# Sharing the left-over pairs of a three-layer interaction network across all chunks

## The diff under test

The 12 left-over pairs of layer 0 become the squares of the fields 0 to 11. Their products for all chunks are made once, at the start, on 96 partitions (12 fields x 8) by one multiplication, one rounding and one subtraction; high and low parts are stored to memory, and each chunk from 1 on loads its 3 x 12 rows into a tile of its own, kind R, of which TensorE does the one matmul. So the seventh tile needs no product, rounding or subtraction in a chunk any more. In the chunks 1 to 14 one more couple of layer 2 is split in place of exact, and some kinds are exchanged: in every such chunk 14 couples are S and 5 are D. Before, an even chunk had 14 S besides the left-over tile and 4 D, an odd one 13 S and 5 D. The kinds of chunk 0 and the layers 1 and 2 of the last chunk stay.

```diff
-E, S, D = "E", "S", "D"
-KINDS = ("DSES", "SDESSDSSES", "SSDSSESESS")
-KINDS_ODD = ("DSES", "SDSSESSDES", "SDSSESDESS")
-KINDS_LAST = ("SDES", "SDSSSSSDES", "DSESESDSSD")
+E, S, D, R = "E", "S", "D", "R"
+KINDS = ("DSER", "SSDSESDSES", "SSDSSESDSS")
+KINDS_ODD = ("DSER", "SDSSSESDES", "SSDSSEDSSS")
+KINDS_LAST = ("SDER", "SDSSSSSDES", "DSESESDSSD")
 KINDS_FIRST = ("EEEE", "EEEEEEESEE", "EESEESESES")
...
-FIELD_CUTS = (0, 3, 5, 1 + TILES0)
+FIELD_CUTS = (0, 3, 5, TILES0)
+REST_ROWS = REST * 8
...
+            def store_rest():
+                sp.wait_ge(rest_hi_ready, 1)
+                sp.dma_start(rest_hi, rest_hi_made.bitcast(fp32)).then_inc(rest_stored, 16)
+                sp.wait_ge(rest_lo_ready, 1)
+                sp.dma_start(rest_lo, rest_lo_made.bitcast(fp32)).then_inc(rest_stored, 16)
+
+            def load_rest(c):
+                if c == 1:
+                    sp.wait_ge(rest_cleared, 1)
+                    sp.wait_ge(rest_stored, 2 * 16)
+                else:
+                    sp.wait_ge(rest_used, c - 1)
+                j, half = divmod(c, 2)
+                for first, part in ((0, rest_lo), (BLOCK, rest_hi), (2 * BLOCK, rest_hi)):
+                    rows = part.rearrange("(f j) t x -> j f (t x)", j=8)[j, :, half * COLS:(half + 1) * COLS]
+                    sp.dma_start(rest_tile[first:first + REST, :].bitcast(fp32), rows).then_inc(rest_loaded, 16)
...
             load_fields(0, 2)
+            sp.dma_start(w_exact[0][0:ROWS_REST, TILES0 - 1, :], w0_rest).then_inc(w0_rest_loaded, 16)
+            sp.dma_start(rest_fields, x_rest).then_inc(rest_fields_loaded, 16)
             load_early(0)
...
             load_fields(1, 2)
+            store_rest()
             for p in range(QUADS):
                 load_weights(2, p)
+            load_rest(1)
             for c in range(LAST):
                 for q in range(2):
                     load_spread(c + 1, q)
                 if c + 2 < CHUNKS:
-                    wait_multiplied(sp, 0, c + 1, COUPLES[0] - 1)
+                    wait_multiplied(sp, 0, c + 1, COUPLES[0] - 2)
                     for p in range(3):
                         load_fields(c + 2, p)
-                for q in range(2, QUADS):
+                load_spread(c + 1, 2)
+                if c + 2 < CHUNKS:
+                    load_rest(c + 2)
+                for q in range(3, QUADS):
                     load_spread(c + 1, q)
...
+            def multiply_rest():
+                dve.wait_ge(rest_fields_loaded, 16)
+                nc.vector.tensor_tensor(rest_raw, rest_fields, rest_fields, ALU.mult).then_inc(rest_raw_ready, 1)
...
             multiply(0, 1, range(EARLY))
+            multiply_rest()
             for c in range(CHUNKS):
...
+            def split_rest_lo():
+                pool.wait_ge(rest_hi_ready, 1)
+                nc.gpsimd.tensor_tensor(rest_lo_made, rest_raw, rest_hi_made.bitcast(fp32),
+                                        ALU.subtract).then_inc(rest_lo_ready, 1)
+
+            split_rest_lo()
             for layer, c, k in LOW:
...
+                    elif what == "rest":
+                        pe.wait_ge(rest_loaded, 3 * 16 * c)
...
+                    if what == "rest":
+                        passes += [(w_hi[0][:, len(SPLIT_TILES[0]) - 1, :], rest_tile, ROWS_REST)]
+                        tiles = 0
...
             spread_maps1(0)
+            act.wait_ge(rest_raw_ready, 1)
+            nc.scalar.activation(rest_hi_made, rest_raw, ACT.Copy).then_inc(rest_hi_ready, 1)
```

More of the change, by code:

```diff
@@ L48, in split_of @@
 def split_of(layer, c, couples=None):
-    return [k for k in (couples or range(COUPLES[layer])) if kinds(layer, c)[k] != E]
+    return [k for k in (couples or range(COUPLES[layer])) if kinds(layer, c)[k] in S + D]
 def tiles_of(layer, wanted):
     return [t for t in range(LAYER_TILES[layer]) if any(kinds(layer, c)[t // 2] in wanted for c in (0, 1, 2, 3, LAST))]
-SPLIT_TILES = [tiles_of(n, S + D) for n in range(3)]
+SPLIT_TILES = [tiles_of(n, S + D + R) for n in range(3)]
 assert SPLIT_TILES[0][:-1] == list(range(len(SPLIT_TILES[0]) - 1)) and SPLIT_TILES[0][-1] == TILES0 - 1
-assert all(k[0][-1] != E for k in (KINDS, KINDS_ODD, KINDS_LAST)) and KINDS_FIRST[0] == E * COUPLES[0]
+assert all(k[0][-1] == R for k in (KINDS, KINDS_ODD, KINDS_LAST)) and KINDS_FIRST[0] == E * COUPLES[0]
 assert all(k[n][-1] != E for k in (KINDS, KINDS_ODD, KINDS_LAST) for n in (1, 2))
@@ L70 @@
 SPREAD_RING = 7
-W0_CUTS = (0, 2, TILES0)
+W0_CUTS = (0, 2, TILES0 - 1)
 W0_PARTS = 2
@@ L90 @@
 assert SUM_DIRECT_AT <= SUM_LAST_AT <= KEPT and MAPS1_AT <= KEPT and FINISH_AT <= MAPS1_AT
-FIELD_CUTS = (0, 3, 5, 1 + TILES0)
+FIELD_CUTS = (0, 3, 5, TILES0)
+REST_ROWS = REST * 8
+REST_RAW = (2, 3)
 def segments():
@@ L120, in schedules @@
             kind = kinds(layer, c)[k]
-            todo.append(("exact" if kind == E else "hi", layer, c, k))
-            if kind != E:
+            todo.append(({E: "exact", R: "rest"}.get(kind, "hi"), layer, c, k))
+            if kind in S + D:
                 pending.append((at + LO_LAGS[layer], layer, c, k))
@@ L204, in pair_places @@
     for field in range(REST):
-        partner = taken[field].pop()
+        partner = taken[field].pop(0)
+        assert partner == field
         for first in range(0, 3 * BLOCK, BLOCK):
@@ L212, in pair_places, with cin_kernel @@
     return left, right, used
-def cin_kernel(nc, x_fields, x_spread, w0, w1, w2, b, out):
+def cin_kernel(nc, x_fields, x_rest, x_spread, w0, w0_rest, w1, w2, b, rest_lo, rest_hi, out):
     fp32 = mybir.dt.float32
@@ L236, in cin_kernel @@
         bias = sb("bias", [128, 3])
-        fields = sb("fields", [128, 1 + TILES0, COLS])
+        fields = sb("fields", [128, TILES0, COLS])
+        rest_tile = sb("rest_tile", [ROWS_REST, COLS], fp32r)
         field_copies = fields[:, 0, :]
@@ L248, in cin_kernel @@
         sums = sb("sums", [128, 2, 2 * STORED * EXAMPLES])
-        w0_staged = raw[:, :, :, :].rearrange("p r t c -> p (r t c)")[:, 0:2 * TILES0 * OUT].rearrange(
+        w0_staged = raw[:, :, :, :].rearrange("p r t c -> p (r t c)")[:, 0:2 * (TILES0 - 1) * OUT].rearrange(
             "p (t h s) -> p t h s", h=2, s=OUT)
+        rest_fields, rest_raw = [raw[0:REST_ROWS, place, :, :] for place in REST_RAW]
+        rest_hi_made = hi[0:REST_ROWS, HI_RING - 1, :, :]
+        rest_lo_made = lo[0:REST_ROWS, LO_RING - 1, :, :]
         z = [pb(f"z{n}", [128, COLS]) for n in range(3)]
@@ L259, in cin_kernel @@
         w0_loaded = [sem(f"w0_loaded{p}") for p in range(W0_PARTS)]
+        w0_rest_loaded = sem("w0_rest_loaded")
+        rest_fields_loaded = sem("rest_fields_loaded")
+        rest_raw_ready = sem("rest_raw_ready")
+        rest_hi_ready = sem("rest_hi_ready")
+        rest_lo_ready = sem("rest_lo_ready")
+        rest_stored = sem("rest_stored")
+        rest_cleared = sem("rest_cleared")
+        rest_loaded = sem("rest_loaded")
+        rest_used = sem("rest_used")
         warm_ready = sem("warm_ready")
@@ L295, in wait_contracted @@
                 engine.wait_ge(exact_used, PLACE[E][layer, c, k] + 1)
+            elif what == "rest":
+                engine.wait_ge(rest_used, c)
             else:
@@ L309, in tiles_in, with wait_rest_made @@
             return min(2, LAYER_TILES[layer] - 2 * k)
[L311 to L316, removed]
+        def wait_rest_made(engine, place, ring):
+            if place == ring - 1:
+                engine.wait_ge(rest_stored, 2 * 16)
         def low_part(layer, c, k):
-            if rest(layer, k):
-                return hi[low_rows(layer, k), PLACE["SD"][layer, c, k] % HI_RING, 0:1, :]
             return lo[:, USED[layer, c, k] % LO_RING, :, :]
@@ L412, in multiply @@
             def multiply(layer, c, couples):
+                couples = [k for k in couples if kinds(layer, c)[k] != R]
                 for k in couples:
@@ L417, in multiply @@
                     if layer == 0:
-                        rows = ROWS_REST if k == COUPLES[0] - 1 else 128
+                        rest = k == COUPLES[0] - 1
+                        rows = REST if rest else 128
                         ahead = c == 1 and k < EARLY
@@ L424, in multiply @@
                         by = early[:, 0, :] if ahead else copies if c else field_copies
-                        by_field = (early if ahead else fields)[0:rows, 1 + 2 * k:1 + 2 * k + tiles, :]
+                        first = 0 if rest else 1 + 2 * k
+                        by_field = (early if ahead else fields)[0:rows, first:first + tiles, :]
                     else:
@@ L439, in multiply @@
                             dve.wait_ge(s_lo_ready, S_LOW[COUPLE[S][count - RAW_RING]] + 1)
+                        elif count == REST_RAW[1]:
+                            dve.wait_ge(rest_lo_ready, 1)
                         products, ready = raw[0:rows, count % RAW_RING, 0:tiles, :], raw_ready
@@ L458, in split_lo @@
                 wait_low_free(dve, count)
```

(57 more changed lines are left out.)

## The program it belongs to

```python
x0 = xk = inputs                       # (512, 39, 16)
for idx, (W, b) in enumerate(params):  # W: (39, maps, 128), maps = 39, 64, 64
    z = jnp.einsum('bhd,bkd,hks->bsd', x0, xk, W) + b[None, :, None]
    z = jax.nn.relu(z)
    if idx != 2:
        xk = z[:, :64, :]
        direct.append(z[:, 64:, :])
    else:
        direct.append(z)
return jnp.sum(jnp.concatenate(direct, axis=1), axis=-1)
```

## Where the time went without the edit

| what | value |
|---|---|
| time, median of 3 (lowest, highest) | 558.72 us (558.68, 558.73) |
| profiled execution: its time, its span | 558.81 us, 557.0 us |
| PE busy (TensorE) | 550.5 us, 99% |
| DVE busy (VectorE) | 527.8 us, 95% |
| POOL busy (GpSimd) | 519.1 us, 93% |
| ACT busy (ScalarE) | 381.9 us, 69% |
| granted TensorE clock | 1.00 |
| chain of waits, last long piece | PE, 71.97 to 553.56 us, 1825 instructions |
| DMA | 122.18 MB, 219 GB/s over the span |

### Profiler output for the unedited kernel

The page is one execution under the profiler, slowest core; times in us unless marked ns, Lnnn a source line. Parts: engine busy times, 40 slices in busy tenths (PEclk is TensorE's granted clock), DMA queues, the critical chain, the costliest instruction groups (busy, mean ns, idle before and its releaser), DMA issues.

```text
span 557.0 us, 6221 instructions
## 1 busy us (share of the span) xinstructions
PE 550.5 (99%) x2016; PEld 378.4 (68%) x2016; DVE 527.8 (95%) x490; ACT 381.9 (69%) x430; POOL 519.1 (93%) x236
## 2 busy tenths in 40 slices
PE   8999999999999999999999999999999999999997
PEld 3446667777677767777777767767677777777765
DVE  4679999999999999999999999999999999999976
ACT  1357676867768687686767768677766867767654
POOL 0359999999999999999999999999999999999995
PEclk9999999999999999999999999999999999999999
DMA  8997481845838185492826749185482836746000
GB/s 332 416 409 323 149 350 54 303 202 198 331 114 331 84 304 234 155 374 79 334 118 230 298 151 351 47 298 220 172 358 75 307 146 238 300 131 227 21 2 9
DMA packets 21633, 122.18 MB, mean 219 GB/s; under 512 B 2528, under 2 KB 3552, under 8 KB 11360
## 3 DMA queue, kind: packets, MB, share of 16 engines
q1 hardware_dynamic: 21312, 121.51, 57.2%
q10 hardware_dynamic: 288, 0.26, 0.2%
HBM read 121.24 MB, written 0.52 MB: 219 GB/s over the span
## 4 chain that ended last, share of the span: by engine, by line
PE 91%; POOL 3%; issue 2%; DMA 1%; DVE 1%; ACT 1%; SPq 0%
PE z L632 91%; POOL lo L536 3%; DMA fields<-x_fields 1%; DVE exact L445 1%; POOL w_lo L552 0%; ACT maps L696 0%; DVE raw L445 0%; ACT hi L677 0%; ACT final L717 0%; DVE sums L474 0%; SPq L381 0%; SPq L352 0%
## 5 line engine op out<-in xcount | busy, mean ns | idle before, releaser
L536 POOL TENSOR_TENSOR lo<-raw,hi 128x1024 fp32r<-128x1024 f32 x206 | 487.9, 2401 | 8.8 <-ACT hi L677 6.6
L677 ACT ACTIVATE hi<-raw 128x1024 fp32r<-128x1024 f32 (+1 forms) x221 | 225.7, 1031 | 121.7 <-DVE raw L445 110.9
L445 DVE TENSOR_TENSOR raw<-spread,maps 128x1024 f32<-128x1024 f32 x192 | 228.4, 1210 | 3.2 <-ACT maps L696 1.7
L632 PE MATMUL z<-hi,w_hi 128*128 128x512 f32 (+1 forms) x563 | 227.8, 409 | 0.0
L632 PE MATMUL z<-hi,w_lo 128*128 128x512 f32 x517 | 203.9, 394 | 0.0
L632 PE MATMUL z<-lo,w_hi 128*128 128x512 f32 x548 | 192.0, 440 | 0.2 <-POOL lo L536 0.2
L632 PE MATMUL z<-exact,w_exact 128*128 128x512 f32 (+1 forms) x378 | 176.5, 594 | 1.3 <-issue 0.8
L632 PEld LDWEIGHTS z<-lo,w_hi 128*128 128x128 f32 x548 | 102.5, 188 | 50.6 <-issue 28.9
L632 PEld LDWEIGHTS z<-hi,w_hi 128*128 128x128 f32 (+1 forms) x563 | 105.7, 188 | 32.5 <-issue 6.7
L632 PEld LDWEIGHTS z<-exact,w_exact 128*128 128x128 f32 (+1 forms) x378 | 70.7, 189 | 63.2 <-issue 51.6
L632 PEld LDWEIGHTS z<-hi,w_lo 128*128 128x128 f32 x517 | 96.9, 188 | 23.8 <-issue 0.7
(11 more groups left out here) (22 smaller groups left out, 76.8 us busy)
## 6 DMA issues: line engine op xcount, KB each, us to landing
spread<-x_spread SPq DMA_DIRECT2D x80, 1024.0 KB, 8.3
fields<-x_fields SPq DMA_DIRECT2D x31, 768.0 KB, 6.9
fields<-x_fields SPq DMA_DIRECT2D x15, 512.0 KB, 5.5
w_exact<-w SPq DMA_DIRECT2D x10, 256.0 KB, 14.6
spread<-x_fields SPq DMA_DIRECT2D x1, 768.0 KB, 10.1
raw<-w SPq DMA_DIRECT2D x1, 640.0 KB, 6.7
spread<-x_fields SPq DMA_DIRECT2D x1, 512.0 KB, 10.7
out<-sums SPq DMA_DIRECT2D x8, 64.0 KB, 7.9
```

The costliest lines, as they stand in the source:

```text
L445: nc.vector.tensor_tensor(products, by_field, by[0:rows, :].unsqueeze(1).to_broadcast([rows, tiles, COLS]), ALU.mult).then_inc(ready, 1)
L536: nc.gpsimd.tensor_tensor(low_part(layer, c, k), raw[low_rows(layer, k), PLACE[S][layer, c, k] % RAW_RING, 0:tiles_in(layer, k), :], hi[lo ...
L632: mm = nc.tensor.matmul(z_of(layer, c)[:, :], w[0:rows, :], part[0:rows, :], start=(step == FIRST_STEP[layer, c] and p == 0), stop=(step = ...
L677: nc.scalar.activation(hi[0:rows, count % HI_RING, 0:tiles, :], products, ACT.Copy).then_inc(hi_ready, 1)
```

## A guess before measuring

TensorE was taken to set the pace, with GpSimd and VectorE close behind. The gain was 4.5 - 1.2 - 0.3 = 3.0 us, giving 555.7 us, between 553.9 and 558.2 us.

## On the chip

Run time stayed within half a per cent, up by 0.15%.

The changed kernel takes 559.48 us (22 runs, 559.05 to 561.75), the kernel before 558.79 us (22 runs): a ratio of 1.0015, 95% interval [1.0009, 1.0021]. So it is slower by 0.15%, 0.7 us, where 3.0 us less had been forecast; 559.48 us lies outside the range given.

What follows compares the result with a forecast made beforehand.

Steps and rivals of the forecast that it cites:

- TensorE's saving: Chunks 1 to 14: one exact couple (1.72 us) becomes a split one (1.40 us), 0.32 us a chunk, 4.5 us in all.
- The deduction: 1.2 us taken off the gain for TensorE waiting on low parts, as GpSimd is left with almost no slack.
- GpSimd and VectorE nearly full: Busy 93% and 95% of the span; the moved work was to shrink GpSimd by 2.5 us and VectorE by 1.6 us.
- The feared outcome: Odd chunks, each 1.11 us longer on GpSimd, outrun the rings; TensorE waits 7.8 us, kernel 562.0 us; chance of slower 0.09.
- 0.3 us for the start: Start: making the squares falls mostly in waiting time, added load nearly offset by shorter first-layer loads; 0.3 us taken off.

## Review

### Why the prediction was wrong

It forecast 555.7 us, 3.0 us less than before, and the kernel became 0.7 us slower. The saving of the steady chunks came close to the forecast; the start was mis-sized by more than ten times.

- **TensorE's saving.** One exact couple fewer in each of 14 chunks was put at 0.32 us each, 4.5 us, and 1.2 us were taken off for waiting on GpSimd. From chunk 3 to chunk 13 the changed kernel needs 331.53 us where the kernel before needed 334.57: 0.30 us a chunk. With nothing made at the start, the 12 left-over pairs left out and all else as changed, the kernel took 555.08 us, 3.7 us under the kernel before, where 3.3 us had been forecast without the cost of the start; part of the rest is that this run loads fewer bytes ahead of layer 1, which begins at 16.68 us instead of 17.48. With the shared squares alone and the couples left exact it took 561.97 us, so the extra couple brings 2.5 us. From the end of chunk 0 to the end of the last chunk the changed kernel wins 2.85 us, where 3.3 us had been forecast. The deduction was therefore somewhat small: from 110 us on TensorE's weight loads waited 2.6 us for GpSimd's low parts, against 0.9 us before. In direction and size this step held.
- **GpSimd and VectorE nearly full.** The forecast said that they would shrink along with TensorE and that GpSimd would be left with almost no slack. They did not shrink: with the work of the start GpSimd was busy for 519.3 us (519.1 before) and VectorE for 530.5 (527.8), while TensorE went from 550.5 to 548.3. The slack was judged rightly: GpSimd ran 188 subtractions of 2.367 us without a pause, 33.1 us a chunk, which is TensorE's pace too. The feared outcome, odd chunks with 14 subtractions falling behind on GpSimd, did not come: the 331.53 us are 33.15 us for odd and even chunks on average, with GpSimd's 33.1 inside it.
- **The step that failed: 0.3 us for the start.** The prediction held that making the squares falls into time that the engines spend waiting, and that the added load is nearly offset by shorter ones. Taking the making away brought 559.48 down to 555.08 us: it costs 4.4 us, and this is the main cause of the outcome. The 0.3 us were meant with the shorter loads of the first layer counted in; so counted, the sharing alone cost 561.97 - 558.79 = 3.2 us. A gain of 3.7 us without the making, less 4.4 us for it, is the 0.7 us by which the kernel became slower.
- **Where the 4.4 us lie: the load, 1.8 us.** Without the 384 KB load of the fields to be squared the kernel took 557.65 us. By bytes the trade was nearly even, but this load goes to 96 partitions, and while it was in the queue, from 8 to 12 us, the DMA engines moved 308 GB/s where they moved 427 before and 401 without it (290 to 308 in the four kernels with the load, 401 to 427 in the three without, with the engines fully busy in all). Everything behind it comes later, and VectorE stands waiting for those loads at the start: layer 1 began at 18.83 us instead of 17.48. The Trainium skill's page "SBUF — State Buffer" (section "Door 1: The DMA port swizzle") maps partitions 0 to 63 to the eight even ports and 64 to 127 to the eight odd ones, so that 96 partitions give an even port twice the bytes of an odd one. As an estimate by that map, the load takes as long as one to 128 partitions, 512 KB, which is 1.2 us at 427 GB/s. The lower rate agrees in direction, but 1.2 us is less than the 1.83 us measured, and no run here tried another shape; so why the rate fell stays open.
- **Where they lie: at 55 to 64 us, 2.6 us.** The run without the load still took 557.65 - 555.08 = 2.57 us more than the run without the making, and two delays of VectorE remain in it. First, the last load of repeated fields for chunk 1 comes 0.73 to 0.81 us late. Two stores of 384 KB stand ahead of it, and the left-over rows of chunk 1 can be loaded only when these have landed, so nothing new is put into the changed kernel's queue from 27.6 to 35.2 us. Second, the small subtraction for layer 2's weights (64 x 128) takes 2.0 to 2.1 us instead of 0.62, until the GpSimd instruction beside it has ended. The first brings about the second: in the two runs GpSimd is at the same place (its seven subtractions start at 45.46 and 45.48 us), but VectorE comes at 60.04 instead of 59.24 us, misses the end of one GpSimd instruction at 59.7 us and waits out the next one, to 62.0 us. That is 0.80 us for coming later and 1.50 us for the longer instruction, and chunk 0 ends 2.31 us later (74.87 against 72.56 us). With the small subtraction given to GpSimd, and load and stores as changed, the kernel took 556.78 us, 2.7 us less than the changed kernel.
- **Why the small subtraction waits.** The Trainium skill's page "SBUF — State Buffer" (section "Who interferes with whom") says that a VectorE instruction with two SBUF inputs contends with a GpSimd instruction that reads SBUF, and that whichever comes second is blocked. The trace agrees: in all six kernels where VectorE does it, this subtraction, whose inputs are both in SBUF, ended 0.15 to 0.16 us after the GpSimd instruction it met (64.01 after 63.86 us in the changed kernel). VectorE's 128 x 1024 products with the maps or copies and its low parts, which read one input from PSUM (the memory that TensorE writes), kept to 1.21 to 1.23 us beside the same stream.
- **What stays open.** Whether the late load is due to the 768 KB of the stores or to the stop of the queue. The DMA engines stayed busy through most of the stop (share 0.99 to 1.05 from 28 to 36 us), and by bytes the stores are an estimated 1.9 us at 418 GB/s. The run that moved the load of the rows behind two others does not tell, as it ended at 563.14 us because TensorE then waited for these rows. No run removed the late load alone.
- **Why nothing was won back.** Prediction and trace agree that TensorE and GpSimd are full in the steady chunks. So a microsecond lost before 97 us was not won back: without the making chunk 0 ended 4.17 us earlier than in the changed kernel, and the last chunk still 4.20 us earlier. The start deserved the care that went into the chunks: it was one sentence without a row.

### What to carry to other kernels

When a change makes something once instead of in every pass, price the once by its own rows: what stands in the DMA queue behind the new load, what the queue waits for, and which instruction moves beside which. Where the engines that pace the steady stretch have no slack, as here, a delay of the start reaches the end undiminished (4.17 us at chunk 0, 4.20 us at the last). A short VectorE instruction with both inputs in SBUF beside a GpSimd stream costs by the moment at which it comes (here 0.3 to 2.1 us for the same 64 x 128). Here it paid to give it to GpSimd itself; moving it to a time when GpSimd is idle was not tried.

### What the runs showed of the hardware that had not been expected

- The same VectorE subtraction of 64 x 128 took 0.32, 0.61, 0.62, 1.54, 2.04 and 2.11 us in six kernels, by how far the GpSimd instruction beside it had got: it ended 0.15 to 0.16 us after that one each time. On GpSimd it took 0.46 us.
- 384 KB to 96 partitions cost the loads behind it more than its bytes: at the 427 GB/s of before they are 0.9 us (393,216 bytes), and leaving the load out brought 1.83 us.
- Stores of 384 KB that were issued at 19.1 and 21.5 us had landed only at 35.2 us; the loads of 256 KB issued between 21.9 and 27.6 us took as long (13.9 us in the median), with the DMA engines busy all the while.
- With TensorE standing still from about 39.5 to 44.9 us, waiting for the late rows, the granted clock fell: 0.50 (1.2 of 2.4 GHz) from 44 to 48 us and 0.72 from 48 to 52, then 1.00. How much of that run's loss is the clock's was not separated.
